# Moving 16 second-layer pieces of the first row from one pipeline iteration to the one before it

### Which function is being tuned?

```python
def reference(x, ...):                      # x: (16, 512, 256) f32
    h = layernorm(x)
    q, k, v = heads(h @ Wq + bq), heads(h @ Wk + bk), heads(h @ Wv + bv)   # 16 heads of 16
    o = softmax(causal(q @ k.T / 4)) @ v
    y = merge(o) @ Wo + bo
    x = x + layernorm(y) * gamma + beta
    h = layernorm(x)
    h = concat([h, -h])                                   # 512
    h = relu(s0 * (h @ sign(k0))) * 2                     # first layer, 1024
    h = relu(s1 * (h @ sign(k1))) * 2                     # second layer, 1024
    return x + s2 * (h @ sign(k2))                        # third layer, 256
```

### What does the change do?

For the first row alone the order of the pieces differs. In iteration 2, steps 62 to 77 hold its 16 first-layer pieces on end, and steps 78 to 95 hold 18 second-layer pieces, where there were 2 (steps 94 and 95). In iteration 3 the other 46 second-layer pieces are spread evenly over steps 0 to 61, so that 16 of these 62 steps have none. ScalarE and VectorE follow through `ends`. All other rows and iterations keep their order.

```diff
         L2_AT = MIX_AT + len(MIX)
+        FIRST0 = KF * KC
...
         def piece_at(i, step):
+            if isinstance(i, int) and i == 2 and step >= MIX_AT:
+                f = step - MIX_AT
+                return (True, 1, f) if f < FIRST0 else (True, 2, f - FIRST0)
+            if isinstance(i, int) and i == 3 and step < MIX_AT:
+                done, left = STEPS - MIX_AT - FIRST0, KF * KF - STEPS + MIX_AT + FIRST0
+                if step < 0:
+                    return False, 2, step + done
+                f = step * left // MIX_AT
+                return False, 2, done + f if f < (step + 1) * left // MIX_AT else None
             if step < MIX_AT:
                 return False, 2, step + STEPS - L2_AT
...
         def ends(i, step):
             first, layer, f = piece_at(i, step)
+            if f is None:
+                return first, None
...
                     first, layer, f = piece_at(i, step)
                     row = c if first else cr
-                    if row is not None:
+                    if row is not None and f is not None:
                         if layer == 1:
```

### What did one profiled run look like?

One profiled execution on the slowest core, in us unless ns is written; L12 is line 12 of the kernel. 1 busy time (PEld: TensorE's weight loads), 2 busy tenths in 40 slices (PEclk: granted clock), 3 DMA queues, 4 the chain that ended last, 5 costly groups with the idle time before them and its releaser, 6 DMA issues. The chain is left out here.

```text
span 1381.6 us, 27386 instructions
## 1 busy us (share of the span) xinstructions
PE 1301.5 (94%) x9946; PEld 644.7 (47%) x9946; DVE 937.4 (68%) x1813; ACT 736.8 (53%) x956; POOL 419.5 (30%) x688
## 2 busy tenths in 40 slices
PE   4897789999999999999999999999999999999998
PEld 2333344544545454454545445454544545444554
DVE  6975767767775876767677676768677685844362
ACT  2165355656566565646556564655656565554321
POOL 1322324233232423323242332423243232423110
PEclk9999899999999999999999999999999999999999
DMA  6213031220404022040312204040221203020200
GB/s 181 92 34 124 19 103 33 79 80 17 135 17 125 28 79 80 25 129 17 120 32 79 80 24 128 17 142 15 84 69 39 97 17 127 17 80 16 78 16 16
DMA packets 70358, 92.89 MB, mean 67 GB/s; under 512 B 11244, under 2 KB 41548, under 8 KB 70220
## 3 DMA queue, kind: packets, MB, share of 16 engines
q1 hardware_dynamic: 70220, 91.09, 20.6%
HBM read 36.97 MB, written 25.69 MB: 45 GB/s over the span
## 5 line engine op out<-in xcount | busy, mean ns | idle before, releaser
L588 ACT ACTIVATE probs<-psB,exp_scale 128x1024 f32<-128x1024 f32 x320 | 356.5, 1114 | 254.6 <-PE psB L1152 253.4
L1245 PE MATMUL psC<-h1h,w 128*128 128x512 f16 x992 | 378.8, 382 | 2.1 <-issue 2.1
L1245 PE MATMUL psC<-h1l,w 128*128 128x512 f16 x992 | 376.7, 380 | 0.0
L512 POOL TENSOR_SCALAR_AFFINE_SELECT probs<-probs 128x256 f32<-128x256 f32 (+1 forms) x448 | 200.4, 461 | 417.0 <-ACT probs L588 416.9
L520 POOL TENSOR_SCALAR_AFFINE_SELECT diag<-diag 128x1024 f32<-128x1024 f32 x104 | 113.9, 1095 | 326.9 <-ACT diag L596 326.9
L596 ACT ACTIVATE diag<-psA 128x1024 f32<-128x1024 f32 x104 | 106.6, 1025 | 98.9 <-PE psA L1075 98.3
L1174 PE MATMUL psV<-probs,vv 128*32 128x512 f32 (+3 forms) x2048 | 152.8, 439 | 6.8 <-POOL probs L512 5.6
L1245 PEld LDWEIGHTS psC<-h1h,w 128*128 128x128 f16 x992 | 96.8, 98 | 132.9 <-issue 48.5
L906 DVE SCALAR_TENSOR_TENSOR h1l<-psC,h1h 128x512 f16<-128x512 f32 x124 | 84.0, 687 | 88.0 <-ACT h1h L621 87.2
L1245 PEld LDWEIGHTS psC<-h1l,w 128*128 128x128 f16 x992 | 97.4, 98 | 87.0 <-issue 0.6
L906 DVE SCALAR_TENSOR_TENSOR h2l<-psC,h2h 128x512 f16<-128x512 f32 x124 | 84.9, 685 | 75.7 <-ACT h2h L621 75.7
(11 more groups left out here) (211 smaller groups left out, 1882.4 us busy)
## 6 DMA issues: line engine op xcount, KB each, us to landing
outs<-osum SPq DMA_DIRECT2D x64, 256.0 KB, 2.1
x_in<-in_L_attn_x SPq DMA_DIRECT2D x16, 512.0 KB, 9.7
qS<-qkh SPq DMA_DIRECT2D x32, 256.0 KB
kS<-qkh SPq DMA_DIRECT2D x32, 256.0 KB, 2.8
att<-outs SPq DMA_DIRECT2D x32, 256.0 KB
rsum<-recips SPq DMA_DIRECT2D x32, 256.0 KB
x<-in_L_attn_x SPq DMA_DIRECT2D x16, 512.0 KB, 9.1
out<-x SPq DMA_DIRECT2D x32, 256.0 KB, 2.2
```

What stands on the lines that cost most here:

```text
L512: last = pool.affine_select(out=d, in_=d, compare_op=ALU.is_ge, fill=0.0, base=0, pattern=[[0, d.shape[1]], [1, P]], channel_multiplier=-1)
L588: act.activation(probs[:, slot(par, u), :, :], psB[:, :, :], ACT.Exp, scale=exp_scale[:, 0:1]).then_inc(s_exp, 1)
L1245: done = pe.matmul(c_bank(c, m), w1[:, k, m * P:(m + 1) * P], h1[part][:, k, :], start=(k == 0 and part == 0), stop=(k == KF - 1 and part ...
```

### What were the times without the change?

| what | value |
|---|---|
| median of 3 runs | 1381.28 us (1378.96 to 1383.31) |
| profiled execution | 1383.29 us, its span 1381.6 us |
| TensorE matmul busy | 1301.5 us, 94% of the span |
| VectorE busy | 937.4 us, 68% |
| ScalarE busy | 736.8 us, 53% |
| GpSimd busy | 419.5 us, 30% |
| granted TensorE clock, mean | 0.992 |

### Did it help?

Slower: a run takes 0.59% more time than it did.

The changed kernel takes 1389.58 us (median of 7 runs, 1385.36 to 1392.38) against 1381.28 us, a ratio of 1.0059 with a 95% interval of 1.0045 to 1.0073: 6 to 10 us slower. Its profiled execution took 1387.18 us with a span of 1385.4 us.

The account below looks back on a forecast made before the run. TensorE was taken to bound the kernel, the fourth iteration being nearly solid matmul. Added waits 1.4 + 1.4, plus 0.5 lost to VectorE, less 2.0 filled, gave 1.3 us on 1381.3: 1382.6 us, range 1377.5 to 1387.5.

Parts of the forecast that it names:

- The 16 pieces were to be 6.9 us of TensorE work: Second-layer pieces leaving the fourth iteration for the third: two matmuls each, 0.43 us apart, 6.9 us in all, no matmul disappearing.
- Waits to be filled: Late third iteration: TensorE waits of 0.56, 0.43, 0.64 and 1.36 us, 3.0 us in sum, about 2.0 us coverable.
- The last two: Late third iteration: the 0.64 and 1.36 us waits, which second-layer pieces behind step 78 can mainly cover, about 2.0 us.
- Waits to be added for the two banks: Third iteration, first layer on end: TensorE waits for banks to drain, 1.4 us plus two estimates of 0.7 us.
- the third output: First layer, third iteration: TensorE there at about 176.9 us, first bank's low half off at 178.3 us, 1.4 us wait.
- an estimated 0.7 us twice: Third iteration: a later first-layer output and the first second-layer piece each wait about 0.7 us for a bank drain.
- both terms: Late third iteration: idle time the moved pieces fill, 2.0 us, and bank waits the new order adds, 1.4 + 1.4 us.
- 0.5 us were to be lost to VectorE: Fourth iteration: where VectorE is already busy 7.96 of 8 us it sets the pace, losing 0.5 us of the saving.
- The way to slower that was named: VectorE's order holds the fourth iteration's length while the third takes all 6.9 us: 1388.2 us; slower by over 0.3%, chance 0.24.

### Why was the prediction wrong?

Forecast: 1382.6 us, no change that counts. Measured: 1389.58 us for 1381.28, a ratio of 1.0059 (1.0045 to 1.0073).

The iterations are counted from 0, so iteration 2 is the prediction's third and iteration 3 its fourth.

**The main cause.** The late part of iteration 2 became 8.7 us longer (from row 0's first piece to the start of iteration 3, 24.02 us before, 32.72 after), and iteration 3, from which 6.9 us of TensorE work had been taken, became only 1.3 us shorter (77.83, then 76.51). VectorE sets the pace of iteration 3. With 16 pieces left out of iteration 3 of the kernel before, and nothing else changed, it shortened by 1.8 us and TensorE showed the same wait of 2.62 us for VectorE as in the changed kernel. With VectorE's maxima of that iteration's scores taken over 32 columns of each block instead of all, in both kernels, moving the pieces cut it by 5.2 us (76.19 to 70.98): VectorE held 3.9 of the 5.6 us that did not come back. A wait for a DMA that the emptier iteration reaches too soon, 1.02 us, accounts for more than half of the rest.

**What makes iteration 2 long.** In the changed kernel itself the sum is plain: 6.9 us of moved work, and 4.2 us of waits of the first layer's outputs for their two banks, less 2.6 us of earlier waits that are gone, make 8.5 of the 8.7 us. The bank waits come from the order of the first layer. Setting it on end, with no piece moved, costs 7.0 us there and is as slow as the whole change (ratio 1.0064, 1.0042 to 1.0086). There the scores, the maxima and the masks behind the outputs come later, TensorE has nothing else to do, and its granted clock falls to 0.50 for about 6 us; 32 matmuls in that stretch take 4.30 us instead of 2.36. The moved pieces fill that hole and the clock stays at 1.00: on top of the first layer on end they lengthen iteration 2 by 1.7 us and shorten iteration 3 by 1.3 us, in sum nearly nothing. Counted so, the order of the first layer makes the loss, and the move fails to earn it back. How the 8.7 us are shared between the two depends on which is put in first. Nor would 6.9 us of such work be free with the first layer left spread: as many matmuls added to the late iteration 2 of the kernel before cost 4.2 us, more than the 1.3 to 1.8 us that iteration 3 returns.

**Step by step.**

- The 16 pieces were to be 6.9 us of TensorE work, with no matmul gone: right. Both kernels have 9946 matmuls, and TensorE's busy time is 1301.5 and 1300.3 us.
- Waits to be filled: about 2.0 us of the 3.0 us listed. Of these the 0.56 us stayed; the other three, and one of 0.32 us that was not listed, became 0.17 us in all, so 2.6 us went. The last two, 0.64 and 1.36 us, were covered by second-layer pieces as described (with a bank wait of 0.73 us ahead of them). Those of 0.43 and 0.32 us lie right behind bank waits in the new order, so no second-layer piece filled them.
- Waits to be added for the two banks: 1.4 us for the third output, then an estimated 0.7 us twice. Measured 1.50, 1.02, 0.91 and 0.73 us, 4.2 us in place of 2.8 us. The mechanism was right; there were three more waits, not two, and the 0.7 us had been set without a row for it. The net of both terms is 1.6 us for an expected 0.8 us.
- Of the 6.9 us saved in iteration 3, 0.5 us were to be lost to VectorE. This is the step that failed: 5.6 us were lost (6.9 less 1.3). I took an iteration with almost no waits on TensorE for one that TensorE bounds, and priced VectorE's hold at the one 8 us stretch in which it was full. But VectorE runs through its longest chain there, from the first norm's aggregate to the second norm's result, in 16.34 us before and 16.58 us after, though TensorE has less to do (13.27 us with the maxima shortened). Both engines were full in the same stretch, so less work on one gave almost nothing.
- The way to slower that was named, iteration 3 keeping its length while iteration 2 takes all 6.9 us, at 1388.2 us, is nearly what happened: iteration 3 did give 1.3 us back, and the bank waits came on top. Slower by over 0.3% was given a chance of 0.24 when the row that spoke for it, VectorE 7.96 of 8 us busy, was at hand, and the stated range, up to 1387.5 us, ended below this way's own time.

The chain that paces iteration 3 can be read in the trace of the kernel before (VectorE's timeline: it ends a wait, then runs nearly without one until the next scores):

```profile
223.32 0.75 DVE L819 SCALAR_TENSOR_TENSOR qkl<-psC,bqk,qkh 128x512 f16<-128x512 f32 x1 [4.01 <-ACT qkh L580]
...
224.87 0.38 DVE L669 BATCH_NORM_AGGREGATE mv_lny<-stats_lny 128x2 f32<-128x6 f32 x4
...
241.21 1.38 DVE L697 TENSOR_SCALAR y<-x,mv_ln,rstd_ln 128x256 f32<-128x256 f32 x4 [1.36 <-POOL rstd_ln L491]
...
242.50 0.95 DVE L842 TENSOR_REDUCE rm_off<-psA 128x2 f32<-128x768 f32 x1
```

and in that of the changed kernel:

```profile
231.02 0.75 DVE L833 SCALAR_TENSOR_TENSOR qkl<-psC,bqk,qkh 128x512 f16<-128x512 f32 x1 [4.01 <-ACT qkh L594]
...
250.45 0.95 DVE L856 TENSOR_REDUCE rm_off<-psA 128x2 f32<-128x768 f32 x1
```

From the end of the wait of 4.01 us to the next maximum behind the second norm it is 19.18 us before (242.50 less 223.32) and 19.43 us after (250.45 less 231.02), though six of the 16 empty steps (31, 34, 38, 42, 46 and 50), 2.6 us of TensorE work, lie in that stretch. TensorE's waits were 0.64 us there before and are 3.18 us after (2.62 and 0.56): the work that was taken away came back as waits.

The Trainium skill ("Trainium Kernel Development and Optimization", Performance Expectations) calls the busy time of matmuls a bad measure of how close a kernel is to its limit, because matmuls are pipelined. This case agrees that the busy time misleads: the stretch from 226 to 234 us of the kernel before had TensorE 7.83 of 8 us busy, and with 2.6 us of TensorE work less the chain there took as long. That pipelining is the reason is not shown here: VectorE was full in the same stretch.

### What carries over to other kernels?

An engine without waits is not yet the bound: before work is moved away from it, look in that stretch for a second engine that is also full, and price the move by that engine's chain, not by the work that leaves. A test that takes the work out and leaves the rest alone shows this price at once (here 1.8 us for 6.9). Pieces that share two accumulation banks should stay apart by the time until a bank has been emptied, or the queue behind them, scores included, waits with them (here 0.7 to 1.5 us each time, 4.2 us in all).

### What did the runs show of the hardware?

- Matmuls added where TensorE waited kept its clock up. With the first layer on end and nothing behind it, TensorE waited 1.51, 1.02 and 0.91 us for banks and then 1.90 us, up to 192.5 us, for a maximum. Its granted clock was 1.00 until 192 us and 0.50 from 193 to 199 us, the lower of the two levels (1.2 for 2.4 GHz), through one more wait of 2.00 us; 32 matmuls took 4.30 us. With the moved pieces there the clock stayed at 1.00 and the same matmuls took 2.36 us. The Trainium skill ("TensorE: Matmul & The Clock Gate", Part 1) says that "the default state is throttled, and activity releases the throttle"; these two traces agree.
- One longer wait by itself did not lower the clock: in iteration 3 of the changed kernel TensorE waited 2.62 us between stretches of dense matmuls, and the granted clock was 1.00 before, in and after it.
- The start is not the same in every run: the first piece of row 0 came between 170.64 and 174.25 us in these traces, and the order of work ahead of it does not differ between them. Iterations 4 and 8 of the kernel before took 1.4 and 1.7 us more than those of the changed kernel, with the same code. Marks within a trace were steadier than the totals: late iteration 2 took 24.02 us in all three kernels that leave it alone.
